# Sorted rows of a routed expert layer: scattered through memory, or gathered by a list

## The edit

The normed rows are written once, in token order, to `normal_x` (two DMAs from ScalarE's queue), and no row of it is blanked or marked. For each choice two 0-1 tables are made: the row within its tile (`row_hot`) and the tile (`tile_token`, times the token's number) of each token's slot, in bf16. Products of them, 32 matmuls, give for each place of the sorted list the token that it holds. GpSimd gathers rows by that list straight to SBUF, into a ring of 11 pairs: 22 tiles ahead of the experts' loop, and in the loop one more tile after each pair's results. The slots of both choices are worked out at once, the sigmoids and `pick_weights` go behind the experts, the expert weights are split at later tiles, and the first `turn`s and `up(0)` stand among the last tiles of the shared experts.

```diff
-    sorted_x = [nc.dram_tensor(f"sorted_x{f}", (ROWS, RW), F32, kind="Internal").ap() for f in range(2)]
+    normal_x = [nc.dram_tensor(f"normal_x{f}", (T, D), F32, kind="Internal").ap() for f in range(2)]
...
-        xs = [stage[n // 2][:, n % 2 * 2 * D:(n % 2 + 1) * 2 * D].rearrange("p (c d) -> p c d", c=2) for n in range(4)]
+        xs = [xn[:, 2 * n:2 * n + 2, :] for n in range(NT // 2)]
+        xs += [stage[1][:, 2 * D * n:2 * D * n + 2 * D].rearrange("p (c d) -> p c d", c=2) for n in range(RING - NT // 2)]
...
-        expert_split = (4, 5, 7, 8, 10, 11, 13, 14)
+        expert_split = ((7, 8, 9, 10, 11, 12, 13, 14), (2, 7, 9, 10, 11, 12, 13, 14))
+        TOKENS_AT = (6, 7)
...
-                sp.wait_ge(s["scattered"], 32 * NT)
-                def load(p, n):
-                    sp.dma_start(xs[n], sorted_x[f][bass.ds(p * (2 * P), 2 * P), 0:D]
-                                 .rearrange("(c q) d -> q c d", q=P)).then_inc(s["xs_in"][n], 16)
...
             for f in range(2):
                 s = FS[f]
-                pool.wait_ge(blanked[f], 16 * LOAD_ROUNDS if f else 16)
-                pool.wait_ge(s["xn_odd"], NT // 2)
-                for n, slot in enumerate((slot1, slot2)):
-                    pool.wait_ge(s["slots"], n + 1)
-                    for i in range(NT):
-                        pool.indirect_dma_start(
-                            out=sorted_x[f], out_offset=bass.IndirectOffsetOnAxis(ap=slot[:, i:i + 1], axis=0),
-                            in_=xn[:, i, :], in_offset=None).then_inc(s["scattered"], 16)
+                if f == 1:
+                    pool.wait_ge(AS["done"], NT)
+                    make_tables()
+
+                def gather(p, c):
+                    pool.indirect_dma_start(
+                        out=xs[p % RING][:, c, :], out_offset=None, in_=normal_x[f],
+                        in_offset=bass.IndirectOffsetOnAxis(ap=source[:, 2 * p + c:2 * p + c + 1], axis=0))\
+                        .then_inc(gathered[p % RING], 16)
+
+                pool.wait_ge(kept, 32 * (f + 1))
+                pool.wait_ge(s["xt_ps"], NT // 2)
                 pool.wait_ge(s["goals"], 1)
+                for p in range(RING):
+                    if p == NT // 2:
+                        pool.wait_ge(split_exp, 2 * E * (f + 1) - 2)
+                    for c in range(2):
+                        gather(p, c)
+                pool.wait_ge(s["goals"], 2)
                 for p in range(NP):
                     pool.wait_ge(s["ey_sb"], p + 1)
                     for c in range(tiles_in(p)):
                         pool.indirect_dma_start(
                             out=token_y,
                             out_offset=bass.IndirectOffsetOnAxis(ap=goal[:, 2 * p + c:2 * p + c + 1], axis=0),
                             in_=ys[p % 2][:, c, :], in_offset=None).then_inc(s["y_out"][p % 2], 16)
+                    if 2 * RING + p < MAX_TILES:
+                        q, c = divmod(2 * RING + p, 2)
+                        pool.wait_ge(s["ext_ps"], q - RING + 1)
+                        gather(q, c)
...
+                def find_tokens(k):
+
+                    pe.wait_ge(hot_in, 6 * f + 3 * k + 3)
+                    held = banks[:, 2, 2 * P:2 * P + 4 * NP].rearrange("p (a j) -> p a j", a=2)
+                    for i in range(NT):
+                        mm = pe.matmul(held, row_hot[:, k, :, i], tile_token[:, k, i, :, :],
+                                       start=k == 0 and i == 0, stop=k == 1 and i == NT - 1)
+                    mm.then_inc(tokens, 1)
...
                 def turn(p):
-                    n = p % 4
-                    pe.wait_ge(s["xs_in"][n], (p // 4 + 1) * 16)
+                    n = p % RING
+                    pe.wait_ge(gathered[n], gathered_by(f, p))
...
+                for i in range(1, NT - 1):
+                    s_up(i)
+                    s_down(i - 1)
+                    if i == 3:
+                        find_ranks()
+                    if i in TOKENS_AT:
+                        find_tokens(TOKENS_AT.index(i))
+                    s_turn(i)
+                turn(0)
+                pe.wait_ge(s["slots"], 1)
+                four = experts_of(0)
+                regs = {0: four[0:2], 1: four[2:4]}
+                s_up(NT - 1)
+                s_down(NT - 2)
+                turn(1)
+                s_turn(NT - 1)
+                pe.wait_ge(split_exp, 2 * (f + 1) * E)
+                up(0, 0, regs[0])
                 s_down(NT - 1)
-                turn(0)
-                pe.wait_ge(split_exp, 2 * (f + 1) * E)
-                pe.wait_ge(s["slots"], 3)
-                regs = {}
-                for p in range(NP):
+                h_turn(0)
+                for p in range(1, NP):
                     if p % 2 == 0:
                         four = experts_of(p)
                         regs[p], regs[p + 1] = four[0:2], four[2:4]
                     if p + 1 < NP:
                         turn(p + 1)
                     up(p, p % 2, regs[p])
-                    if p >= 1:
-                        down(p - 1, (p - 1) % 2, regs[p - 1])
+                    down(p - 1, (p - 1) % 2, regs[p - 1])
                     h_turn(p)
                 down(NP - 1, 1, regs[NP - 1])
...
+                def hot_rows(k):
+                    if k == 0:
+                        dve.wait_ge(tables, 2 * f + 2)
+                    nc.vector.tensor_tensor(row_hot[:, k], row_table[:],
+                                            row_of[:, k, :].unsqueeze(1).to_broadcast([P, P, NT]), ALU.is_equal)\
+                        .then_inc(hot_in, 1)
+
+                def hot_tiles(k):
+
+                    hot = tile_token[:, k, :, 0, :]
+                    link(nc.vector.tensor_tensor(hot, tile_table[:],
+                                                 tile_of[:, k, :].unsqueeze(2).to_broadcast([P, NT, 2 * NP]), ALU.is_equal))
+                    nc.vector.tensor_scalar(tile_token[:, k, :, 1, :], hot, cst[:, C_NEXT:C_NEXT + 1], None, ALU.mult)\
+                        .then_inc(hot_in, 1)
+                    dve.wait_ge(hot_in, 6 * f + 3 * k + 2)
+                    nc.vector.tensor_tensor(hot, hot, blocks[:, k, :].unsqueeze(2).to_broadcast([P, NT, 2 * NP]), ALU.mult)\
+                        .then_inc(hot_in, 1)
...
-                           2: ((count_tiles,), (first_slots,)), 3: ((second_slots,), None), 6: ((pick_weights,), None)}
+                           2: ((mark_both,), (split_resident, 4) if f == 0 else None),
+                           3: ((count_tiles,), (first_rows,)), 4: ((find_slots,), (hot_rows, 0)),
+                           5: ((hot_tiles, 0), (hot_rows, 1)), 6: ((hot_tiles, 1), (tile_offsets,)),
+                           8: ((tokens_and_goals,), None)}
```

More of the change, by code:

```diff
@@ L45, in tiles_in @@
     return min(2, MAX_TILES - 2 * p)
-LOAD_ROUNDS = NP // 4 - 1
-BLANK_TILES = 2 * NP // LOAD_ROUNDS
-assert BLANK_TILES * LOAD_ROUNDS == 2 * NP
 ROWS = NP * 2 * P
-RW = D + 2
+RING = 11
+WHOLE = 3.0 * 2 ** 22
 W_GATE = 0
@@ L69 @@
 C_J = C_TRI + E * E
-C_TOKEN = C_J + 2 * NP * E
-C_TILE = C_TOKEN + NT
-C_END = C_TILE + 2 * NP
+C_TILE = C_J + 2 * NP * E
+C_EMPTY = C_TILE + 2 * NP
+C_ROW = C_EMPTY + 2 * NP
+C_BLOCK = C_ROW + P
+C_NEXT = C_BLOCK + 2 * NT
+C_END = C_NEXT + 1
 def resident_chunks():
@@ L161, in build @@
         w2 = sb("w2", [P, NT], F32)
+        route = {name: sb("r_" + name, [P, NT], F32) for name in ("m1", "m2", "den")}
         ident = cst[:, C_ID:C_ID + P]
@@ L167, in build @@
         eh = sb("eh", [P, E, EW], F32R, ffn_ctx)
+        t_ctx = ExitStack()
+        sb("first_pieces", [P, E // 2, EW], F32R, t_ctx)
+        row_table = sb("row_table", [P, P, NT], BF16, t_ctx)
+        tile_table = sb("tile_table", [P, NT, 2 * NP], BF16, t_ctx)
+        row_hot = sb("row_hot", [P, 2, P, NT], BF16, t_ctx)
+        tile_token = sb("tile_token", [P, 2, NT, 2, 2 * NP], BF16, t_ctx)
+        t_ctx.close()
         el = sb("el", [P, E, EW], F32R, ffn_ctx)
         stage = [sb(f"stage{n}", [P, STAGE], F32, ffn_ctx) for n in range(2)]
-        xn = sb("xn", [P, NT, RW], F32, ffn_ctx)
@@ L171, in build @@
-        blank = sb("blank", [P, RW], F32, ffn_ctx)
-        route = {}
+        xn = sb("xn", [P, NT, D], F32, ffn_ctx)
         for name, shape, dt in (
-                ("lg", [P, NT, E], F32), ("c", [P, NT, E], F32), ("oh1", [P, NT, E], F32), ("oh2", [P, NT, E], F32),
-                ("m1", [P, NT], F32), ("m2", [P, NT], F32), ("i1", [P, NT], F32),
-                ("den", [P, NT], F32),
+                ("lg", [P, NT, E], F32), ("c", [P, NT, E], F32), ("oh", [P, 2, NT, E], F32), ("hr", [P, 2, NT, E], F32),
+                ("i1", [P, NT], F32),
@@ L177, in build @@
                 ("cnt", [P, E, NT], F32), ("te", [P, E], F32), ("ee", [P, E, E], F32), ("inc", [P, E], F32),
-                ("rk", [P, NT + 1, E], F32), ("sl1", [P, NT], F32), ("sl2", [P, NT], F32),
```

(160 more changed lines are left out.)

73 lines of the change are left out of this document (14 added, 59 removed).

## What the kernel has to compute

```python
def ffn(xf):                                   # xf: layer-normed rows (2048, 256)
    scores = sigmoid(xf @ gate_w.T)            # 8 experts
    topk_w, topk_idx = top_k(scores, 2)
    topk_w = topk_w / (topk_w.sum(-1, keepdims=True) + 1e-20) * 2.5
    shared = silu(xf @ shared_wg.T) * (xf @ shared_wu.T) @ shared_wd.T     # inner width 352
    h = silu(einsum('td,efd->etf', xf, exp_wg)) * einsum('td,efd->etf', xf, exp_wu)   # 176
    all_out = einsum('etf,edf->etd', h, exp_wd)
    picked = all_out[topk_idx, arange(T)[:, None]]
    return shared + (topk_w[..., None] * picked).sum(1)
x = x + 0.5 * ffn(layernorm(x))
x = x + attention(layernorm(x))
x = x + 0.5 * ffn(layernorm(x))
```

## Baseline

| what | before |
|---|---|
| time, median of 3 | 645.2 us (643.36 to 646.84) |
| profiled execution, its time and its span | 649.31 us, 647.5 us |
| PE, PEld busy | 520.6 us (80%), 429.2 us (66%) |
| DVE, ACT, POOL busy | 409.7 us (63%), 268.2 us (41%), 233.2 us (36%) |
| mean granted TensorE clock | 0.895 of full speed |
| HBM read, written | 34.27 MB, 31.34 MB |
| POOL scatter of sorted rows (L542) | 64 times, 65.3 us busy, mean 1020 ns |
| POOL scatter of results (L549) | 78 times, 74.8 us busy, mean 959 ns |

### Its profile

The page is one execution under the profiler, slowest core; times in us unless marked ns, Lnnn a source line. Parts: engine busy times, 40 slices in busy tenths (PEclk is TensorE's granted clock), DMA queues, the critical chain, the costliest instruction groups (busy, mean ns, idle before and its releaser), DMA issues.

```text
span 647.5 us, 11327 instructions
## 1 busy us (share of the span) xinstructions
PE 520.6 (80%) x3970; PEld 429.2 (66%) x3970; DVE 409.7 (63%) x828; ACT 268.2 (41%) x432; POOL 233.2 (36%) x316
## 2 busy tenths in 40 slices
PE   0789978999934558979989979877889978999930
PEld 0489968999933436646666655445479977999930
DVE  5667754556538887566788675525567754556627
ACT  1754432333324125555465454442654432333310
POOL 0307751444443445334442222220007751444430
PEclk9999998999975757988999996877699998999975
DMA  6595756666436855275175270000105755443239
GB/s 233 164 296 176 212 150 162 196 200 200 159 125 214 105 76 76 45 81 87 15 100 75 28 100 2 4 0 6 73 1 158 219 151 116 127 127 110 79 121 326
DMA packets 63710, 79.26 MB, mean 122 GB/s; under 512 B 16428, under 2 KB 50156, under 8 KB 63660
## 3 DMA queue, kind: packets, MB, share of 16 engines
q1 hardware_dynamic: 54716, 57.79, 39.7%
q0 software_dynamic: 6816, 18.69, 7.9%
q10 hardware_dynamic: 2128, 2.10, 1.0%
HBM read 34.27 MB, written 31.34 MB: 101 GB/s over the span
## 4 chain that ended last, share of the span: by engine, by line
PE 38%; DVE 15%; POOL 5%; issue 4%; DMA 4%; ACT 3%; SPq 1%; DVEq 0%; POOLq 0%; ACTq 0%
PE banks L342 7%; PE banks L889 7%; PE banks L344 6%; PE banks L343 6%; POOL sorted_x L542 5%; DVE smax L1187 4%; PE banks L870 3%; PE banks L839 2%; DVE x L1350 2%; DVE x L1344 2%; PE banks L1080 2%; PE banks L1098 1%; DVE loT L1161 1%; DVE stats L1312 1%; DMA qst<-mT 1%
## 5 line engine op out<-in xcount | busy, mean ns | idle before, releaser
L1187 DVE TENSOR_REDUCE smax<-banks 128x2 f32<-128x1024 f32 (+2 forms) x80 | 96.3, 1217 | 33.6 <-PE banks L853 33.4
L549 POOL DMA_INDIRECT token_y<-ys,goal x78 | 74.8, 959 | 117.7 <-DVE ys L1548 106.1
L542 POOL DMA_INDIRECT sorted_x<-xn,slot x64 | 65.3, 1020 | 97.3 <-DVE slot L1453 78.4
L606 ACT ACTIVATE prob<-banks 128x1024 f32<-128x1024 f32 x80 | 80.1, 1026 | 34.6 <-PE banks L870 34.5
L487 POOL TENSOR_SCALAR_AFFINE_SELECT prob<-prob 128x256 f32<-128x256 f32 x96 | 36.8, 407 | 79.1 <-ACT prob L606 78.5
L342 PE MATMUL banks<-eh,exh 128*128 x156 | 54.6, 350 | 0.0
L870 PE MATMUL banks<-qst,kst 50*128 50x512 f32 (+3 forms) x256 | 41.3, 384 | 14.2 <-DVE smax L1187 11.1
L343 PE MATMUL banks<-el,exh 128*128 x156 | 51.1, 328 | 0.0
L344 PE MATMUL banks<-eh,exl 128*128 x156 | 51.1, 328 | 0.0
L889 PE MATMUL banks<-prob,v 128*32 128x128 f32 (+3 forms) x512 | 46.4, 511 | 3.3 <-issue 1.4
L342 PE MATMUL banks<-eh,ehh 128*128 x156 | 44.0, 282 | 4.1 <-DVE ehl L1541 4.1
(11 more groups left out here) (187 smaller groups left out, 1365.3 us busy)
## 6 DMA issues: line engine op xcount, KB each, us to landing
stage<-sorted_x SPq DMA_DIRECT2D x40, 256.0 KB, 3.0
stage<-w_exp SPq DMA_DIRECT2D x16, 608.0 KB, 4.9
sorted_x<-blank SPq DMA_DIRECT2D x1, 5160.0 KB, 22.5
sorted_x<-blank SPq DMA_DIRECT2D x4, 1290.0 KB, 7.3
qst<-hiT SPq DMA_DIRECT2D x32, 128.0 KB, 4.0
kst<-hiT SPq DMA_DIRECT2D x32, 128.0 KB, 6.0
eh<-token_y SPq DMA_DIRECT2D x8, 512.0 KB, 7.4
x<-x_in SPq DMA_DIRECT2D x4, 512.0 KB, 5.3
```

The costliest lines, as they stand in the source:

```text
L542: pool.indirect_dma_start(out=sorted_x[f], out_offset=bass.IndirectOffsetOnAxis(ap=slot[:, i:i + 1], axis=0), in_=xn[:, i, :], in_offset=N ...
L549: pool.indirect_dma_start(out=token_y, out_offset=bass.IndirectOffsetOnAxis(ap=goal[:, 2 * p + c:2 * p + c + 1], axis=0), in_=ys[p % 2][:, ...
L606: nc.scalar.activation(prob_all[:, (ROW_UNITS * g + u) % NPR, :, :], pair_of("score", g, u), ACT.Exp, scale=HD ** -0.5).then_inc(s["p"], 1)
L1187: nc.vector.tensor_reduce(dst, o, X, ALU.max).then_inc(s["mx"], 1)
```

## Forecast, written ahead of the run

TensorE was taken to bound both the shared stage and the experts' loop. 645 - 15 + 9 + 29 gave some 668 us; the prediction was 667 us, 8 times in 10 between 649 and 681.

## Timing with the edit

Change in run time: +5.8%.

The changed kernel takes 684.2 us (median of 4 runs, 681.77 to 687.1); the kernel before, run beside it, 646.02 us (643.36 to 648.43). The ratio is 1.0584, with a 95% interval from 1.0548 to 1.062. The profiled execution took 683.14 us, with a span of 681.3 us against 647.5 us before: 33.8 us more in the two traces.

What follows compares the result with a forecast made beforehand.

Steps and rivals of the forecast that it cites:

- The hole and the fill (-15): Between shared and routed experts: TensorE's 9 us with 3.07 of work, plus loop fill, go; 7.5 us a layer, 15 both.
- the tables (+9): Shared stage: 32 more matmuls, 2 us a layer, and VectorE's passes for the 0-1 tables, 2.5 us a layer; together 9.
- The waits (+29): Experts' loop: late gathers stall turns of pairs 18 and 19 some 6.3 us each, 17 about 2; 14.5 a layer, 29 both.
- The lag from copy to landed rows: Experts' loop: 0.70 us from copy, scatters 1.27 us apart, a third issue, then 2.40 us of DMA; 6.9 us.
- while the clock may fall: Experts' loop: remark that TensorE's clock may drop as the turns of the last pairs stall; no size given.
- the 645 of the sum: Whole kernel: the time in us before the change, from which the forecast's savings and costs were counted.
- The strongest way to a faster kernel: Experts' loop: GpSimd's queue runs further ahead, last pairs' rows arrive in time, near 639 us; faster by over 0.5%: 0.09.

## Afterwards

### Why the prediction was wrong in size, and right in mechanism

Forecast were 667 us (649 to 681), as a sum of -15 us for the hole between shared and routed experts, +9 for tables and their products, and +29 for gathers that come too late; measured were 684.2.

**The main cause.** The kernel became slower because TensorE stands idle for the rows of the last pairs, 30.9 us in the two layers, and then runs in part at the lower clock. The change puts the gather of one tile behind each pair's two scatters on GpSimd's queue, and TensorE asks for the last pairs right after the results that release their gathers. In the second layer the gather for the last pair was issued at 640.32 us, 3.54 us after the copy of the results began (636.78), landed 3.59 us later, and TensorE had stood for 6.87 us. Three such waits make 15.4 and 15.5 us in the two layers, and the granted clock is 0.64 and 0.70 in the stretches with the two long ones of the second layer, where it was 1.00 before them. With nothing changed but the place of the gathers, three tiles earlier in the same queue, the kernel took 641.66 us.

**The hole and the fill (-15) and the tables (+9).** The net of -6 was near: up to the first `h_turn` (the turn of the first pair's hidden values) the layers are 2.7 and 5.9 us shorter, 8.6 together. In the traces of three further runs, which change nothing for TensorE ahead of the loop, it is 6.6 to 7.8, so up to 2 us of the 8.6 may be scatter. The products were priced well, as the 32 matmuls of a layer take 1.04 + 1.03 us against 2 taken. VectorE's compares of 2048 numbers were priced at 2.4 us at most and take 1.22, half of that. In the second layer, from its last turn of x to the first `h_turn`, TensorE works 65.65 of 75.38 us before and 66.77 of 70.35 after: 6.2 us of idle time are gone and 1.1 us of work are added. How the idle time splits into hole, VectorE's tables and the moved sigmoids was not measured.

**The waits (+29).** Near: 1.77, 6.82 and 6.85 us in the first layer, 1.69, 6.95 and 6.87 in the second, against 2 and twice 6.3 forecast. That is 30.9 in both, where 29 was taken. In part this is luck. The lag from copy to landed rows, forecast as 6.9 us, adds the gather's own issue to a DMA time of 2.40 us that already counts from the start of the issue (the scatter issued at 624.27 in the kernel before); without it the rows give 5.9. The gather then took up to 3.77 us, so that the lag behind pair 16's results was 7.1 (636.78 to 643.91).

**The step that failed: "while the clock may fall" stood in the text without a price.** The growth of the loops, from the first `h_turn` to the last copy of results, is 42.6 us, not 29. Its parts: 30.9 of waits; about 8.3 of lower clock, by which the loops got shorter when the waits were filled with matmuls that nobody reads (3.0 us in the first layer, 5.4 in the second); 2.3 us that remain also where the gathers are issued early (loops of 83.02 and 83.30 us against 82.10 and 81.94); and about 1 us that is left over. The rows of the kernel before had a warning: in the 9 us with the old hole, 3.07 of them work, the granted clock was 0.74, where the loop ran at 0.99. The last two waits of a loop, each longer than the 5.9 us that TensorE stood in that hole, had to be charged for the matmuls behind them; measured, these cost some 2.6 us each in the second layer and 1.3 to 1.7 in the first. With 8.3 us for it the sum is 676. The rest up to 684 is smaller: 1.9 us more of waits, the 2.3 and 1 of the loops, 4.4 by which the medians differ more than the traces, and 1 by which the kernel before took more than the 645 of the sum, less 2.6 by which the part ahead of the loops came out better.

The Trainium skill, in "TensorE: Matmul & The Clock Gate", under "What's actually happening", says that "the default state is throttled, and activity releases the throttle." The runs here agree: matmuls with no reader, put in place of the idle time, held the granted clock at 1.00 and brought 8.5 us back.

The time from a gather's issue to its landing was taken from a scatter, 2.40 us; the gathers behind the three waits of the second layer took 2.78, 3.77 and 3.59. The Trainium skill, in "DMA: Bandwidth & Descriptors", under the software-driven path ("Anatomy of one DMA — SWDGE (gpsimd) path"), fits a fixed 2.0 us and 1 us for each 436 KB; for the 128 KB of a tile that is an estimate of 2.3 us by that page, and the measured gathers are up to 1.5 us above it.

**The strongest way to a faster kernel** was that the last rows are there in time, ending near 639 us. The trace of the change shows that they are not; with the gathers three tiles earlier it took 641.66 us, so the 639 was near for that case.

### What to carry to other kernels

A prefetch that waits for a consumer's result has to lead by the whole lag from that result to landed data, here 0.7 us of copy, 0.3 us to the queue, two issues of some 1.3 us ahead of it and some 3.6 us of DMA, 7.1 us together, at the end of the loop too: count for the last items in which iteration they are issued and in which they are asked for. Where a loop uses two tiles an iteration and refills one, its lead shrinks step by step, so a loop that is full and at full clock for 16 pairs says nothing on the last three. An idle gap of TensorE in a dense stretch can cost more than its length: gaps of 6.8 to 7.0 us cost 1.3 to 2.6 us more here, in matmuls at the lower clock behind them, and the gap of 1.69 us left the granted clock at 1.00. A gap that the kernel already has shows whether the clock falls in it, here to 0.74.

### What the runs showed that was not expected

- Waits of the same length cost unequal amounts of clock: 3.0 us in the first layer and 5.4 in the second, with waits that agree within 0.2 us; why was not tried. With each gather ahead of its pair's scatters, waits of 4.26 and 4.42 us still brought the clock down, to 0.65 and 0.81 in the stretches behind them, and the matmuls behind the first took as long as behind 6.95 us (6.48 and 6.53 us from turn to `h_turn`).
- The loop's period is 4.26 us in the changed kernel and 4.26 with the gathers three tiles earlier, but 4.20 before, all at a granted clock of 1.00: in the second layer the third to fifth `h_turn` start at 549.80, 554.00, 558.19 us before and at 560.85, 565.12, 569.38 after. It makes about 1 us a layer. Matmuls of `up` start 0.162 us apart on average in place of 0.160, those of `down` 0.120 in place of 0.117; what slows them was not tried.
- VectorE compares 2048 bf16 numbers to a table in 1216 ns, while 640 of them, where the compared value is repeated along the innermost dimension, take 814 ns: 0.59 and 1.27 ns a number. What makes the difference was not tried. By tile, changed kernel (min, median and max ns, first and last start, shapes):

```profile
L1490 DVE TENSOR_TENSOR row_hot<-row_table,row_of x4: 1216/1216/1216, 54.4 to 511.5; 128x2048 bf16<-128x2048 bf16 x4
...
L1497 DVE TENSOR_TENSOR tile_token<-tile_table,tile_of x4: 814/814/815, 56.3 to 513.4; 128x640 bf16<-128x640 bf16 x4
```
